# Ternary weights rounded through int16 on VectorE, and a rebuilt x stage in the tail of a Mamba and BitLinear kernel

## The chip, the cores and the metric

The kernel runs on eight cores of one Trainium2 chip. Each core takes 512 rows of one of four sequences of 1024 rows; the cores do not exchange data. The time is that of the slowest core in device microseconds, from the program's start to its end. Five engines work side by side: TensorE (matmuls and transposes), VectorE, ScalarE, GpSimd, and SyncE, which issues the DMAs. Each works its own queue in order, and semaphores tie the queues together.

## What is computed

```python
x = x + ssm(layernorm(x))     # selective scan, 16 states, 512 channels
x = x + ffn(layernorm(x))     # two BitLinear layers with an exact GELU between

def ternarize_weights(w):
    gamma = jnp.mean(jnp.abs(w))
    return jnp.sign(jnp.round(w / (gamma + EPS))) * gamma

def bitlinear(x, w):          # einsum of quantised x with ternary w
    xn = layer_norm(x)
    x_hat = absmax_quant(xn)  # clip(xn * 128 / max|xn|) * max|xn| / 128
    return einsum('bsd,od->bso', x_hat, ternarize_weights(w))
```

The two weight matrices are 512 x 2048 each. The kernel holds them as eight slabs of 128 x 2048: slabs 0 to 3 are the first matrix, 4 to 7 the second.

## The kernel before

**Lead stage.** A core needs the scan's state at its first row, so it first works through the half ahead of its own (the lead). 64 steps, one for each of 16 states and 4 channel groups, each end in one VectorE multiply that sums its product (L1305, L1308). For 48 of them TensorE makes a fill in PSUM (`by_diagonal`, L951), in three banks; for the other 16 (`POOL_STEPS`) GpSimd makes the product (`direct`, L505) and ScalarE writes the decay into the fourth bank (L686). ScalarE makes each decay (L678) at most eight ahead. Other work is set into this loop by hand: the table `AT` gives, for each piece, the step at which its engine takes it. Among these pieces are the own half's transposes, its z and its softplus (`abs_z`, `exp_z`, `one_plus`, `correction`, `positive`, `log_z`, `add_ln`, `du`), GpSimd's diagonals (`DIAG_AT`, L491), and the first weight matrix: its mean magnitude (`magnitudes`, `gamma`) and its ternary values.

**Ternary values.** GpSimd multiplies a slab by 1/gamma and adds 1.5 x 2^23 in f32 (`round_weights`, L311), in place. Then either ScalarE takes the Sign of the difference (`signs_on_act`, L316; slabs 0, 2, 4, 6), or VectorE subtracts and clips above, and clips below (`signs_on_dve`, L321 and L323; slabs 1, 3, 5, 7). The buffers `cb` first hold slabs 0 to 3, then the broadcast C, which SyncE loads once a slab's ternary values are there.

**Own stage.** For each of 64 steps TensorE makes a fill (L951 or L959), ScalarE a decay and, for twelve states, scaled copies of B (`scale_b`, L698), VectorE the scan (L1334), GpSimd or VectorE the product with C (L547, L1319), and TensorE gathers it into the output's banks `y` (L981). The last eight steps run in two halves of rows; ScalarE hands the state over between them (`carried`). ScalarE also sums the magnitudes of slabs 4 to 7 there (`magnitudes_second`, L783) and then loads the Gelu table.

**Tail.** There are four tiles of 128 rows. For each, VectorE adds the scan's output to x (`add_x`, L1354), takes the mean and variance (L1359, L1360) and centres (L1361, all in `centre_x`), takes the largest magnitude and quantises (`quantise_x`, L1366 to L1371). TensorE transposes the tile (`transpose_x`, L1091); ScalarE copies the result as f16 (`hi_x`, L826) and VectorE writes what is missing from it (`low_part`, L1395). TensorE multiplies the two parts with the first matrix (`z`, L1069, four groups of eight matmuls a tile) into the four banks of `y`. GpSimd works out the tile's scale in nine instructions on one column (`scale_x`, L568 to L576). ScalarE takes Gelu (L803), then the mean, the centring (L814) and the squares (L821); VectorE quantises (`quantise_h`, L1377 to L1389); transposes, high and low parts follow as before (L1100, L831, L1395), and the second matrix (`project`, L1117). `finish` (L1407) scales, adds x, and SyncE stores. The order of each engine's calls is written out by hand at the end of its block.

Of the kernel before, what the change touches and what calls it, by code (L numbers as in the profile page):

```python
# [5 lines left out]
ALU = mybir.AluOpType  # L6
ACT = mybir.ActivationFunctionType
AX = mybir.AxisListType
F32 = mybir.dt.float32
F16 = mybir.dt.float16  # L10

# [6 lines left out]
ROUNDER = 1.5 * 2.0 ** 23  # L18
# [8 lines left out]
def build(nc, x_own, x_lead, wx_t, wdt_t, b_dt, a_log, d_param, w_pieces, out):  # L27
# [69 lines left out]
    SIGN_BY_DVE = (1, 3, 5, 7)  # L97


    ABS_AT = (0, SPLIT // 2, SPLIT - 2, SPLIT)  # L100
# [4 lines left out]
        pe_ut0=4, pe_ut1=5, pe_ut2=5, pe_ut3=7, pe_dc0=9, pe_dc1=10, pe_dc2=13, pe_dc3=14, pe_bt=18, pe_z0=22,  # L105
# [14 lines left out]
    DIAG_AT = [None, None, 4, 4, 9, 17, 22, 27, 27, 41, 43, 56]  # L120

    with ExitStack() as ctx:
# [21 lines left out]
        minus_rounder = sb("minus_rounder", [P, 1])  # L144


        w = sb("w", [P, WP, F], F16)
        wsum = sb("wsum", [P, WP + 1])
# [96 lines left out]
        rounded = sem("rounded")  # L245
        clipped = sem("clipped")
        tern_dve = sem("tern_dve")
        tern_act = sem("tern_act")
# [37 lines left out]
        SIGN_BY_ACT = [k for k in range(WP) if k not in SIGN_BY_DVE]  # L286
        tern_of = [(tern_dve, SIGN_BY_DVE.index(k) + 1) if k in SIGN_BY_DVE else (tern_act, SIGN_BY_ACT.index(k) + 1)
                   for k in range(WP)]
# [20 lines left out]
        def round_weights(pool, k, values):  # L309

            nc.gpsimd.tensor_scalar(values, values, inv_gam[:, k // CG:k // CG + 1], ROUNDER, ALU.mult, ALU.add).then_inc(rounded, 1)  # L311

        def signs_on_act(act, k, values):

            act.wait_ge(rounded, k + 1)
            nc.scalar.activation(w[:, k], values, ACT.Sign, bias=minus_rounder[:, :]).then_inc(tern_act, 1)  # L316

        def signs_on_dve(dve, k, values):

            dve.wait_ge(rounded, k + 1)  # L320
            nc.vector.tensor_scalar(w[:, k], values, ROUNDER, 1.0, ALU.subtract, ALU.min).then_inc(clipped, 1)  # L321
            dve.wait_ge(clipped, SIGN_BY_DVE.index(k) + 1)
            nc.vector.tensor_scalar(w[:, k], w[:, k], -1.0, None, ALU.max).then_inc(tern_dve, 1)  # L323
# [21 lines left out]
        xst6 = sb("xst6", [P, TILES, 6])  # L345
# [6 lines left out]
        pchain = sem("pchain")  # L352
        x_centred = sem("x_centred")
        xq_ready = sem("xq_ready")
# [17 lines left out]
        XMEAN, XVAR, XA, XK, XMAX = range(5)  # L372
# [20 lines left out]
        with nc.Block() as block:  # L393
            @block.sync
            def _(sp):
# [44 lines left out]
            def _(pool):  # L440
# [12 lines left out]
                nc.gpsimd.memset(minus_rounder[:, :], -ROUNDER).then_inc(const_ready, 1)  # L453
                nc.gpsimd.memset(dsum[:, :, 0:1], 0.0).then_inc(const_ready, 1)
                pool.wait_ge(const_ready, 6)
# [1034 lines left out]
```

## Time and profile before

| | us |
|---|---|
| median of three runs (lowest to highest) | 257.68 (257.31 to 258.01) |
| profiled execution | 257.53 |
| its span on the slowest core, core 4 | 255.7 |
| spans of the eight cores | 252.7 to 255.7 |
| core 6, with the highest mean granted clock (1.000; core 4: 0.979) | 252.7 |
| TensorE busy, all stages | 226.9 (89%) |
| VectorE busy | 214.4 (84%) |
| ScalarE busy | 199.5 (78%) |
| GpSimd busy | 162.4 (64%) |

A busy share is a mean over the whole span. Which engine holds a stage up is seen only in that stage: in its windows, in the idle time ahead of an instruction and in what ended it.

### The profile page before, as it was taken

The numbers are of one execution on the slowest core, as the hardware profiler recorded it, in microseconds if no ns is written. First come the engines' busy times: TensorE is split into PE (matmuls) and PEld (weight loads), VectorE is DVE, ScalarE is ACT, GpSimd is POOL, SyncE is SP. The second block draws the span as 40 slices with busy tenths as digits, with TensorE's granted clock in tenths as the row PEclk, the third lists the DMA queues.
The fourth block names the chain that finished last, engine by engine and source line by source line (L and its number), as shares of the span: only waits on it lengthen the run. The fifth ranks groups of instructions, "written<-read, shape, count | busy, mean of one in ns | idle before, by whom it ended". The sixth has DMA issues, their size and how long they took to land. (4 is left out here: it accounts for less than half of the span.)

```text
span 255.7 us, 4552 instructions; the slowest of 8 cores (252.7 to 255.7 us)
## 1 busy us (share of the span) xinstructions
PE 226.9 (89%) x1574; PEld 178.2 (70%) x1574; DVE 214.4 (84%) x360; ACT 199.5 (78%) x325; POOL 162.4 (64%) x184
## 2 busy tenths in 40 slices
PE   5878569999778996999999989988999978999995
PEld 5747468777777995889897877965754534555574
DVE  3569955977999989999999999999999899879431
ACT  2349896999979999999978959989428899885210
POOL 3014796999689504998989999988368882041000
PEclk9999968999999999799999999999999999999999
DMA  6898600000053289910000000000000000001101
GB/s 154 259 337 256 205 0 0 4 5 0 3 192 137 44 287 264 331 67 0 3 3 0 3 0 0 3 0 0 5 0 0 3 1 0 0 3 40 42 37 48
DMA packets 4672, 17.47 MB, mean 68 GB/s; under 512 B 1237, under 2 KB 1493, under 8 KB 2986
## 3 DMA queue, kind: packets, MB, share of 16 engines
q1 hardware_dynamic: 4650, 17.18, 21.4%
q8 instruction: 13, 0.21, 0.4%
q14 instruction: 9, 0.07, 0.1%
HBM read 16.09 MB, written 1.09 MB: 67 GB/s over the span
## 5 line engine op out<-in xcount | busy, mean ns | idle before, releaser
L547 POOL TENSOR_TENSOR pp<-hh,cb 128x512 f32<-128x512 f32 (+1 forms) x62 | 73.4, 1216 | 21.3 <-DVE hh L1334 20.2
L678 ACT ACTIVATE w<-delta,neg_a 128x512 f32<-128x512 f32 x64 | 45.3, 722 | 6.4 <-DVE hh L1334 6.4
L981 PE MATMUL y<-ident,pp 128*128 128x128 f32 x256 | 42.8, 286 | 6.6 <-POOL pp L547 4.0
L1334 DVE TENSOR_TENSOR_SCAN hh<-w,hst,aux 128x512 f32<-128x512 f32 (+1 forms) x40 | 42.8, 1100 | 1.4 <-PE aux L951 1.1
L981 PEld LDWEIGHTS y<-ident,pp 128*128 128x128 f32 x256 | 28.7, 143 | 15.9 <-POOL pp L547 11.7
L1334 DVE TENSOR_TENSOR_SCAN hh<-w,hst,dbu 128x512 f32<-128x512 f32 (+1 forms) x32 | 37.0, 1194 | 0.6 <-PE dbu L959 0.4
L951 PE MATMUL dbu<-bs,dut 128*128 128x128 f32 x256 | 34.1, 286 | 0.9 <-DVE w L1308 0.6
L951 PEld LDWEIGHTS dbu<-bs,dut 128*128 128x128 f32 x256 | 32.2, 201 | 3.1 <-issue 2.4
L698 ACT ACTIVATE bs<-dut,bt 128x512 f32<-128x512 f32 x48 | 34.3, 721 | 0.0
L678 ACT ACTIVATE w<-dsum,neg_a 128x512 f32<-128x512 f32 x48 | 31.5, 713 | 0.0
L1069 PE MATMUL y<-w,delta 128*128 128x512 f16 x128 | 29.4, 379 | 1.5 <-DVE delta L1395 1.5
L1117 PE MATMUL aux<-w,cb 128*128 128x512 f16 (+1 forms) x128 | 26.8, 352 | 0.0
L1308 DVE SCALAR_TENSOR_TENSOR w<-w,dbu 128x512 f32<-128x512 f32 x32 | 21.4, 681 | 3.3 <-PE dbu L951 3.2
L951 PE MATMUL aux<-bs,dut 128*128 128x128 f32 x128 | 18.2, 287 | 6.4 <-DVE w L1308 4.2
L1069 PEld LDWEIGHTS y<-w,delta 128*128 128x128 f16 x128 | 12.3, 98 | 15.1 <-DVE delta L1395 2.5
L951 PEld LDWEIGHTS aux<-bs,dut 128*128 128x128 f32 x128 | 16.5, 200 | 8.9 <-issue 6.5
L505 POOL TENSOR_TENSOR pp<-work_lead,hh 128x512 f32<-128x512 f32 x16 | 20.8, 1309 | 2.4 <-DVE pp L1305 2.3
L1117 PEld LDWEIGHTS aux<-w,cb 128*128 128x128 f16 x128 | 12.5, 98 | 9.0
L959 PE MATMUL aux<-ident,bs 128*128 128x128 f32 x104 | 16.6, 274 | 0.8 <-DVE hh L1334 0.6
L831 ACT ACTIVATE cb<-y 128x512 f16<-128x512 f32 x12 | 7.0, 592 | 10.9 <-PE y L1100 10.9
L959 PE MATMUL dbu<-ident,bs 128*128 128x128 f32 x88 | 14.4, 287 | 0.2 <-ACT bs L698 0.2
L491 POOL TENSOR_TENSOR bs<-ident,bt 128x512 f32<-128x512 f32 x12 | 12.5, 1052 | 3.2 <-ACT bt L636 3.2
(186 smaller groups left out, 451.8 us busy)
## 6 DMA issues: line engine op xcount, KB each, us to landing
cb<-in_w_pieces SPq DMA_DIRECT2D x4, 1024.0 KB, 10.5
cb<-c_dram SPq DMA_DIRECT2D x4, 1024.0 KB, 6.7
xl<-in_x_lead SPq DMA_DIRECT2D x4, 256.0 KB, 4.0
xo<-in_x_own SPq DMA_DIRECT2D x2, 512.0 KB, 9.0
hh<-b_dram SPq DMA_DIRECT2D x1, 1024.0 KB, 8.1
work_lead<-in_w_pieces SPq DMA_DIRECT2D x1, 1024.0 KB, 6.9
dsum<-in_w_pieces SPq DMA_DIRECT2D x1, 1024.0 KB, 11.2
xl<-in_w_pieces SPq DMA_DIRECT2D x1, 1024.0 KB, 13.2
```

The costliest lines, as they stand in the source:

```text
L491: nc.gpsimd.tensor_tensor(lead_dg[:, j] if c == LEAD else dg[:, j % 2], ident[:, :].unsqueeze(1).to_broadcast([P, NT, P]), bt[:, c, :, n:n ...
L505: nc.gpsimd.tensor_tensor(pp[:, k % 4], work[LEAD][:, a * CH:(a + 1) * CH], b_wide[:, n - DIRECT[0]], ALU.mult).then_inc(direct_done, 1)
L547: nc.gpsimd.tensor_tensor(pp[:, r % 4, lo:hi], hh[:, r % 4, lo:hi], cb[:, n // per, n % per * CH + lo:n % per * CH + hi], ALU.mult).then_i ...
L678: nc.scalar.activation(da[:, g % DA], source, ACT.Exp, scale=neg_a[:, a, n:n + 1]).then_inc(exp_ready, 1)
L698: nc.scalar.activation(bs[:, m % BS, t * D:(t + 1) * D], dut[:, OWN, t], ACT.Copy, scale=bt[:, OWN, t, n:n + 1]).then_inc(bs_ready, 1)
L951: i = nc.tensor.matmul(fill[bank_of(f)][:, t * P:(t + 1) * P], dut[:, c, t, a * P:(a + 1) * P], lead_dg[:, j, t] if c == LEAD else dg[:, j ...
L959: i = nc.tensor.transpose(fill[bank_of(f)][:, t * P:(t + 1) * P], bs[:, m % BS, t * D + a * P:t * D + (a + 1) * P], ident[:, :])
L981: i = nc.tensor.matmul(y[:, t, a * P:(a + 1) * P], pp[:, r % 4, t * P:(t + 1) * P], ident[:, :], is_transpose=True, start=(s == 0), stop=( ...
L1069: m = nc.tensor.matmul(zb[:, k], part[:, i, a * P:(a + 1) * P], w1[:, a, k * 512:(k + 1) * 512], start=(v == 0 and a == 0), stop=(v == 1 a ...
L1117: m = nc.tensor.matmul(acc[:, cols], part[:, i % 2, q * P:(q + 1) * P], w2[:, q, cols], start=(k == 0 and v == 0 and a == 0), stop=(k == H ...
L1308: nc.vector.scalar_tensor_tensor(da[:, i % DA], da[:, i % DA], 1.0, fill[bank_of(k)], ALU.mult, ALU.mult, accum_out=hst[:, s:s + 1]).then_ ...
L1334: nc.vector.tensor_tensor_scan(hh[:, r % 4, lo:hi], da[:, (STEPS + s) % DA, lo:hi], fill[bank_of(fill_of_own[r])][:, lo:hi], hst[:, s:s + ...
```

## The change

The ternary values are made on VectorE alone. `round_on_dve` multiplies a slab by 1/gamma and writes it as int16 into the slab's final place, read as int16; `clip_weights` clips this to -1..1 and writes f16 in place. Nothing of it is left to GpSimd and ScalarE, and SyncE's load of C into a slab's buffer waits for the rounding alone. In the tail the add sums the row, ScalarE makes the negative mean, the centred tile and the squares; VectorE keeps the maximum and the quantising; GpSimd's chains use instructions with two operations. The second tile's add comes ahead of the last three scans. The last scans' gathers, the transposes and ScalarE's calls are put into another order, and ScalarE's magnitudes of slabs 4 and 5 move into the own stage. The table `AT`, `POOL_STEPS` and `DIAG_AT` get new steps.

```diff
-    POOL_STEPS = [5, 6, 7, 9, 11, 13, 15, 19, 22, 26, 34, 37, 40, 42, 54, 62]
+    POOL_STEPS = [5, 8, 9, 11, 13, 15, 16, 18, 21, 24, 32, 37, 44, 50, 55, 62]
-    ABS_AT = (0, SPLIT // 2, SPLIT - 2, SPLIT)
+    ABS_AT_STEP = {4: 24, 5: 40}
+    ABS_AT_CARRY = {6: 0, 7: 3}
-        pe_z1=22, pe_z2=22, pe_z3=26, pe_gamma=16, pe_dut0=52, pe_dut1=55, dve_r0=23, dve_z0=32, dve_r1=30, dve_z1=42,
-        dve_gamma=15, abs0=9, abs0b=1, abs1=1, abs2=6, skip_dg=51, act_lead_dut0=0, act_lead_dut1=1, act_lead_dut2=2,
-        act_lead_dut3=2, act_ut0=7, act_ut1=10, act_dc=18, act_bt=20, act_z0=26, act_e0=26, act_z1=28, act_e1=31,
-        act_ln=37, act_dut0=57, act_dut1=62, abs3=1, round0=28, round1=39, round2=42, round3=52, sign0=37, sign1=30,
-        sign2=55, sign3=53, corr0=41, corr1=42, du0=43, du1=58, ln0=37, ln1=48,
+        pe_ut0=3, pe_ut1=5, pe_ut2=6, pe_ut3=9, pe_dc0=7, pe_dc1=9, pe_dc2=13, pe_dc3=13, pe_bt=17, pe_z0=19, pe_z1=20,
+        pe_z2=23, pe_z3=26, pe_gamma=19, pe_dut0=54, pe_dut1=54, dve_r0=25, dve_z0=30, dve_r1=28, dve_z1=41,
+        dve_gamma=22, abs0=7, abs0b=16, abs1=0, abs2=8, skip_dg=31, act_lead_dut0=0, act_lead_dut1=0, act_lead_dut2=4,
+        act_lead_dut3=5, act_ut0=8, act_ut1=11, act_dc=16, act_bt=18, act_z0=23, act_e0=24, act_z1=28, act_e1=28,
+        act_ln=34, act_dut0=61, act_dut1=63, abs3=9, round0=24, round1=40, round2=42, round3=53, sign0=28, sign1=45,
+        sign2=52, sign3=60, corr0=38, corr1=41, du0=42, du1=51, ln0=34, ln1=48,
...
+        def round_on_dve(dve, k):
+            dve.wait_ge(gam_ready, 4 * (k // CG) + 4)
+            nc.vector.tensor_scalar(w_int[:, k], raw[k], inv_gam[:, k // CG:k // CG + 1], None, ALU.mult).then_inc(rounded_dve, 1)
+        def clip_weights(dve, k):
+            dve.wait_ge(*rounding_of[k])
+            nc.vector.tensor_scalar(w[:, k], w_int[:, k], 1.0, -1.0, ALU.min, ALU.max).then_inc(ternary, 1)
...
                 for g in range(CG):
-                    sp.wait_ge(*tern_of[g])
+                    sp.wait_ge(*rounding_of[g])
...
+                def centre_x(i):
+                    act.wait_ge(x1_added, i + 1)
+                    nc.scalar.activation(t[:, XNEG:XNEG + 1], t[:, XSUM:XSUM + 1], ACT.Copy, scale=-1.0 / D).then_inc(x_mean, 1)
+                    act.wait_ge(x_mean, i + 1)
+                    nc.scalar.activation(xq[:, i], xo[:, i], ACT.Identity, bias=t[:, XNEG:XNEG + 1]).then_inc(x_centred, 1)
+                def variance_x(i):
+                    nc.scalar.activation(ut[:, OWN, i], xo[:, i], ACT.Square, bias=t[:, XNEG:XNEG + 1],
+                                         accum_out=t[:, XSQ:XSQ + 1]).then_inc(x_squared, 1)
...
+                centre_x(0)
+                variance_x(0)
+                centre_x(1)
                 hi_x(0)
+                variance_x(1)
+                gelu(0, 0)
+                centre_x(2)
+                centre_x(3)
                 hi_x(1)
+                gelu(0, 1)
+                variance_x(2)
+                gelu(0, 2)
+                variance_x(3)
                 gelu(0, NB - 1)
...
                 keep_warm(dbu[:, 1], WARM_FFN)
+                gather(SECOND + EARLY + 2 - BEHIND)
+                make_fill(SECOND + EARLY + 2)
                 transpose_x(0)
...
+                transpose_x(1)
                 z(0, 2)
-                transpose_x(1)
...
-                    nc.vector.tensor_tensor(xo[:, t], y[:, t], xo[:, t], ALU.add).then_inc(x1_added, 1)
+                    nc.vector.scalar_tensor_tensor(xo[:, t], y[:, t], 1.0, xo[:, t], ALU.mult, ALU.add,
+                                                   accum_out=tiny[:, t, XSUM:XSUM + 1]).then_inc(x1_added, 1)
...
                 add_x(0)
+                scan(SECOND + EARLY)
+                scan(SECOND + EARLY + 1)
+                measure_x(0)
                 quantise_x(0)
+                add_x(1)
...
+                for r in range(SECOND + EARLY + 2, RUNS):
                     scan(r)
+                    if r == SECOND + EARLY + LOW + 1:
                         low_x(0)
                 product(RUNS - 1)
+                measure_x(1)
+                quantise_x(1)
                 add_x(2)
                 add_x(3)
+                low_x(1)
+                measure_x(2)
+                quantise_x(2)
                 gamma(1, ob[:, 1, 0:WP - CG])
+                measure_x(3)
+                quantise_x(3)
                 low_x(2)
+                round_on_dve(dve, CG)
+                clip_weights(dve, CG)
                 quantise_h(0)
                 low_x(3)
+                round_on_dve(dve, CG + 1)
+                clip_weights(dve, CG + 1)
                 quantise_h(1)
```

## Rows read from the trace of the kernel before

**Rows 1.** Windows: stretch, length, busy PE, PEld, DVE, ACT, POOL (instructions), clock, DMA.

```profile
60.00:80.00 20.00, 15.44 (x124) 14.00 (x123) 19.84 (x50) 18.14 (x26) 16.29 (x11) 1.00 0.30 106
...
190.00:210.20 20.20, 18.66 (x91) 8.74 (x89) 18.19 (x33) 17.75 (x37) 16.72 (x33) 1.00 0.00 1
...
220.00:246.00 26.00, 26.00 (x147) 15.13 (x146) 17.73 (x29) 15.04 (x25) 4.46 (x15) 1.00 0.05 21
```

**Rows 2.** VectorE's groups in the lead stage: count, busy, mean ns, idle before.

```profile
L1308 DVE SCALAR_TENSOR_TENSOR w<-w,dbu 128x512 f32<-128x512 f32 x32 | 21.4, 681 | 3.3 <-PE dbu L951 3.2
...
L321 DVE TENSOR_SCALAR w<-cb 128x2048 f16<-128x2048 f32 x2 | 2.5, 1252 | 0.0
...
L1228 DVE TENSOR_REDUCE wsum<-cb 128x1 f32<-128x1024 f32 x2 | 2.4, 1213 | 0.0
L1189 DVE TENSOR_SCALAR dut<-xl 128x1024 f32<-128x1024 f32 x2 | 2.1, 1026 | 3.0 <-ACT xl L645 3.0
L323 DVE TENSOR_SCALAR w<-w 128x2048 f16<-128x2048 f16 x2 | 1.4, 694 | 0.1
```

**Rows 3.** Waits in the own stage: total us, times, longest.

```profile
ACT w L678 <- DVE hh L1334: 6.4, 12, 1.3
```

**Rows 4.** Timeline of TensorE, tail; idle before and releaser in brackets.

```profile
185.50 1.89 PE L1069 MATMUL y<-w,delta 128*128 128x512 f16 x8
...
210.25 1.90 PE L1069 MATMUL y<-w,delta 128*128 128x512 f16 x8 [1.28 <-DVE delta L1395]
...
217.16 0.63 PE L1100 MATMUL dbu<-ident,bs 128*128 128x128 f32 x4 [0.69 <-issue]
```

**Rows 5.** The chain of waits, tail: start, us, what.

```profile
204.82 4.78 DVE bs L1389 x2
...
212.59 1.73 PE y L1069 x8
```

**Rows 6.** Timeline of VectorE, tail.

```profile
179.20 0.69 DVE L1359 BATCH_NORM_STATS2 xst<-xo 128x6 f32<-128x512 f32 x1
...
180.67 0.69 DVE L1366 TENSOR_REDUCE tiny<-dut 128x1 f32<-128x512 f32 x1
...
186.28 0.43 DVE L1319 TENSOR_TENSOR pp<-hh,cb 128x256 f32<-128x256 f32 x1
...
215.04 1.42 DVE L1389 TENSOR_SCALAR bs<-cb,tiny 128x1024 f32<-128x1024 f32 x2
```

**Rows 7.** Timeline of GpSimd, tail.

```profile
186.31 0.44 POOL L568 TENSOR_TENSOR tiny<-tiny,ln_eps 128x1 f32<-128x1 f32 x1
...
189.43 0.19 POOL L576 TENSOR_TENSOR tiny<-tiny,gam 128x1 f32<-128x1 f32 x1
...
206.65 2.40 POOL L311 TENSOR_SCALAR spare<-spare,inv_gam 128x2048 f32<-128x2048 f32 x1
```

**Rows 8.** GpSimd's groups in the lead stage, columns as in rows 2.

```profile
L505 POOL TENSOR_TENSOR pp<-work_lead,hh 128x512 f32<-128x512 f32 x16 | 20.8, 1309 | 2.4 <-DVE pp L1305 2.3
...
L311 POOL TENSOR_SCALAR cb<-cb,inv_gam 128x2048 f32<-128x2048 f32 x4 | 7.9, 1981 | 0.0
L472 POOL TENSOR_TENSOR dut<-xl,dut 128x1024 f32<-128x1024 f32 x2 | 4.7, 2372 | 2.5 <-DVE dut L1189 2.5
```

**Rows 9.** ScalarE's groups in the tail, columns as in rows 2.

```profile
L803 ACT ACTIVATE ut<-y,tiny 128x512 f32<-128x512 f32 x8 | 5.4, 682 | 0.8 <-PE y L1069 0.8
...
L316 ACT ACTIVATE w<-xl,minus_rounder 128x2048 f16<-128x2048 f32 x1 | 2.0, 2011 | 0.0
...
L803 ACT ACTIVATION_READ_ACCUMULATOR cb<-y,tiny 128x1 f32 x8 | 1.5, 194 | 0.0
```

**Rows 10.** Timeline of VectorE, lead stage.

```profile
59.28 1.37 DVE L1189 TENSOR_SCALAR dut<-xl 128x1024 f32<-128x1024 f32 x1 [3.05 <-ACT xl L645]
```

**Rows 11.** Timeline of TensorE, core 4, then core 6.

```profile
34.65 2.04 PE L951 MATMUL aux<-bs,dut 128*128 128x128 f32 x8 [2.15 <-POOL bs L491]
...
34.50 1.13 PE L951 MATMUL aux<-bs,dut 128*128 128x128 f32 x8 [1.91 <-POOL bs L491]
```

More of the change, by code:

```diff
@@ L10 @@
 F16 = mybir.dt.float16
+I16 = mybir.dt.int16
 P = 128
@@ L285, in build @@
         ABS_BY_ACT = [k for k in range(CG) if k not in ABS_BY_DVE]
-        SIGN_BY_ACT = [k for k in range(WP) if k not in SIGN_BY_DVE]
-        tern_of = [(tern_dve, SIGN_BY_DVE.index(k) + 1) if k in SIGN_BY_DVE else (tern_act, SIGN_BY_ACT.index(k) + 1)
-                   for k in range(WP)]
+        ROUND_BY_DVE = [k for k in range(WP) if k not in ROUND_BY_ACT]
+        rounding_of = [(rounded_act, ROUND_BY_ACT.index(k) + 1) if k in ROUND_BY_ACT else (rounded_dve, ROUND_BY_DVE.index(k) + 1)
+                       for k in range(WP)]
         PROD_BY_POOL = [r for r in range(RUNS) if r not in PROD_BY_DVE]
@@ L307, in z_bank, with round_on_act @@
             return y[:, channels(c, g)].rearrange("p a t -> p (a t)")
[L309 to L323, printed above, removed]
+        def round_on_dve(dve, k):
+            dve.wait_ge(gam_ready, 4 * (k // CG) + 4)
+            nc.vector.tensor_scalar(w_int[:, k], raw[k], inv_gam[:, k // CG:k // CG + 1], None, ALU.mult).then_inc(rounded_dve, 1)
+        def round_on_act(act, k):
+            act.wait_ge(gam_ready, 4 * (k // CG) + 4)
+            nc.scalar.activation(w_int[:, k], raw[k], ACT.Copy, scale=inv_gam[:, k // CG:k // CG + 1]).then_inc(rounded_act, 1)
+        def clip_weights(dve, k):
+            dve.wait_ge(*rounding_of[k])
+            nc.vector.tensor_scalar(w[:, k], w_int[:, k], 1.0, -1.0, ALU.min, ALU.max).then_inc(ternary, 1)
         TILES = NT
@@ L369, in build @@
         hmax_ready = sem("hmax_ready")
-        XMEAN, XVAR, XA, XK, XMAX = range(5)
+        XSUM, XSQ, XA, XK, XMAX, XNEG = 0, 1, 2, 3, 4, 25
         HSUM, HNEG, HSQ, HA, HK, HMAX = 5, 9, 10, 11, 12, 13
@@ L526, in _ @@
                             du(OWN, p)
-                    for j in range(CG):
-                        if i == AT[f"round{j}"]:
-                            pool.wait_ge(gam_ready, 4)
-                            round_weights(pool, j, raw[j])
                     for j, at in enumerate(DIAG_AT):
@@ L745, in _ @@
                     for j in range(CG):
-                        if j in SIGN_BY_ACT and i == AT[f"sign{j}"]:
-                            signs_on_act(act, j, raw[j])
+                        if j in ROUND_BY_ACT and i == AT[f"round{j}"]:
+                            round_on_act(act, j)
                     for p in range(PAIRS):
@@ L850, in _ @@
                 gelu(2, 1)
-                square(0)
                 gelu(2, 2)
@@ L864, in _ @@
                         hi_h(i, k)
-                        if i + 1 < TILES and k == 1:
-                            square(i + 1)
+                        if k == 1:
+                            square(i)
             @block.tensor
@@ L1059, in z @@
                         if k == 0:
-                            for j in range(ND):
-                                pe.wait_ge(*tern_of[j])
+                            pe.wait_ge(ternary, ND)
                     if k == 0:
@@ L1285, in _ @@
                     for j in range(CG):
-                        if j in SIGN_BY_DVE and i == AT[f"sign{j}"]:
-                            signs_on_dve(dve, j, raw[j])
+                        if j not in ROUND_BY_ACT and i == AT[f"round{j}"]:
+                            round_on_dve(dve, j)
+                        if i == AT[f"sign{j}"]:
+                            clip_weights(dve, j)
                     for p in range(PAIRS):
```

128 lines of the change are left out of this document (51 added, 77 removed).

## Prediction

> **What bounds the kernel now.** I read the busy time by stage first, then the chain of waits, then the timeline of each engine around the places where the chain leaves an engine. The profiled execution took 257.53 us, its span is 255.7, so 1.83 us lie around the span; the median of the runs shown, 257.68, is 0.15 above it. Sums are made against 257.53.
>
> The program has three stages with different limits. In the **lead stage** (first multiply at 32.6, last at 97.7 us) VectorE is the busiest from 60 to 80 us, 19.84 of 20.00 [rows 1]. Its waits there are small ones for TensorE's fills (3.3 us ahead of one group of 32 multiplies) and one single wait of 3.0 us for the exponential of z [rows 2]. The **own stage** (to 178.5) is VectorE's scans one after the other; ScalarE is only just ahead of them: it waited 6.4 us in all, in 12 pieces, for a scan to free a decay buffer [rows 3]. In the **tail** TensorE carries everything to the end: from 220 us it is busy without a gap, 26.00 of 26.00 [rows 1]. The chain shows where it is held up before that. Its matmuls at 210.25, idle 1.28 us before, wait for VectorE's low part [rows 4], and that stood behind two quantising instructions that took 4.78 us [rows 5]. The same two take 1.42 us for the next tile [rows 6]. What ran beside them is on GpSimd: two weight roundings, the second from 206.65 to 209.05 [rows 7]; VectorE's pair got through at 209.60, only when that had ended. From TensorE's first FFN matmul at 185.50 on, its idle pieces are this 1.28, 0.69 at 217.16 [rows 4] and two of about 0.2: 2.4 us in all.
>
> **The change in the tail.** (1) GpSimd's four roundings go, some 2 us each like those of the lead stage [rows 8], and with them the wait inside the 4.78 us: 3.4 us of VectorE. ScalarE's two Sign instructions go, 2.0 us each [rows 9]. (2) VectorE does four weight slabs instead of two. The row nearest to the new rounding (f32 in, 16-bit out, 2048 wide) is 1.25 us, that nearest to the clip (16-bit in and out) 0.69 [rows 2]; with the overlap of back to back records they cost about 1.75 together. int16 is in no row. The lower end is these rows; the upper end is one element a cycle, as the 1024-wide reduction's 1.21 makes it [rows 2]: about 2.3 us for each of the two. I take the lower end, as widths and sizes are the same: two more slabs are 3.5 us. The Trainium skill, "VectorE: DVE Perf Modes", What auto-detection actually checks, asks for 16-bit tensors, not for floats; by it, too, the sum is made with the lower ends. (3) Off VectorE go the statistics and the centring of four x tiles: from 179.20 to 180.67 they take 1.47 us, 1.4 without the last gap [rows 6], 5.6 in all. The add that now also sums keeps its 0.6 to 0.7 us: the lead's multiply with a sum takes 0.68 [rows 2]. VectorE's tail so shrinks by 3.4 + 5.6 - 3.5 = 5.5 us. (4) ScalarE gains for each tile a one-column instruction (0.2 estimated from the accumulator reads), a 512-wide Identity and a 512-wide Square with its accumulator read; Gelu of that width takes 0.68, its read 0.19 [rows 9]. That is 0.2 + 0.65 + 0.85 = 1.7, times 4 = 6.8 us, against 4.0 removed. (5) GpSimd's chain per x tile has 7 instructions for 9: from 186.31 to 189.62 [rows 7] it took 3.3 us, two steps of 0.19 and their gaps fewer make it 2.7.
>
> Now the order. Before, VectorE went from its first add's end (179.2) through statistics, quantising, five scans and a low part to the last product's end at 186.71 [rows 6]. Without the 1.4 us and with the second add (0.6) moved in, it ends 0.8 earlier. TensorE's 26 warm-up transposes still end at 182.2; a gather and a fill now stand ahead of the x transposes, so the third scan can start at 182.7, just when VectorE is ready. ScalarE's copy of the first tile stands behind the second tile's centring, which waits for the add at 182.6: copy done 184.2, low part 184.9, so the first FFN matmul starts at 184.9 instead of 185.50: **0.6 gained**. The third and fourth add end at 188.1 and 188.7, ahead of TensorE's need at 189.4. GpSimd's scale is there at 187.7; ScalarE then does one Gelu, two centrings, the second tile's copy at 190.7; VectorE, held at that low part, has it at 191.3. TensorE wants it at 192.9: 1.6 us of cover. The third tile's low part comes at 199.2, wanted at 200.2; the fourth at 206.0, wanted at 207.6 (it was 210.25). VectorE's four clips end at about 201, 208, 215.5 and 219.5; the projections want them from 216.3, 2.17 us apart (a group of eight matmuls 1.73 [rows 5], four transposes 0.44). So all of TensorE's idle pieces fall under cover: **2.4 gained**. Where the cover goes, each microsecond that a low part is late costs one. Tail: -3.0, with ends -1.0 (two idle pieces stay) and -3.6 (small latencies go too).
>
> **The change in the lead stage.** Added on VectorE: two more slabs, 3.5 us, as above. Removed: the 3.0 us wait for the exponential. VectorE asked for it at step 23 while ScalarE computed it at its step 26; now it asks at 25, ScalarE does it at 24, and the z matmuls come at 19 and 20 in place of 22. The instruction that waited also took 1.37 us beside a GpSimd rounding [rows 10]; the mean of 1.026 with its twin [rows 2] leaves 0.68 for that: 0.7 more. The waits for fills include some eight of 0.2 us late in the stage, where a fill's record is 1.13 us [rows 11] and VectorE's multiply 0.68 [rows 2]; more work on VectorE there, and GpSimd steps moved from 40, 42 and 54 to 44, 50 and 55, give TensorE that time: 1.5. ScalarE no longer waits for a weight slab before it copies the third transposed tile, so the third fill starts 0.8 earlier: 0.6. Removed in all 5.8. New: VectorE's conversions now meet GpSimd's direct products (1.31 us) and its 1024-wide ones (2.37) [rows 8]. That such pairs exclude each other is what 4.78 against 1.42 shows. GpSimd is busy about half of 57 to 95 us once its roundings are gone; following the two queues I find three or four collisions of 0.6 us: 2.0, of which I count 1.5, as GpSimd also begins later where VectorE holds it. Ends: 0, and 4.8 (eight conversions, each waiting half of a 2.37 us product half of the time). By the Trainium skill, "SBUF — State Buffer", Who interferes with whom, the loser blocks for the whole instruction; this speaks against VectorE as the place for the rounding, and the rows agree (1.37 against 0.68). Lead: -5.8 + 3.5 + 1.5 = **-0.8**.
>
> One more unknown sits here. On the slowest core TensorE's granted clock fell to half (1.2 GHz) after its idle pieces around 32 us: eight fill matmuls at 34.65 took 2.04 us; on core 6, where it stayed at 2.4, 1.13 [rows 11], and core 6's span is 3.0 us shorter. The change shortens that idle by some 0.6 us. Two fills and a half at twice the time are some 2.4 us; that the change takes the fall away on every core would give these; I count 0 and keep it for the low end.
>
> **The own stage.** Two of the four magnitudes, as wide as the Signs and about 2 us each, move from its end into steps 24 and 40 of ScalarE. Behind them on ScalarE are queued decays and the scaled B of later steps. What hides them is that ScalarE runs up to eight decays ahead of the scans and lost 6.4 us to waiting for them [rows 3], much of it behind these two steps; so they cost 0, and up to 0.5 if the stage's start is tight (all 4 without that cover). At its end two magnitudes are left, so the table load comes earlier and the new centring at 179 finds ScalarE free. SyncE waits for the rounding instead of the sign; its loads of C start earlier and nobody waits for them.
>
> **Sum:** 257.53 - 0.8 - 3.0 = 253.7 us.
>
> **The rivals.** (a) *The lock in the lead stage.* The conversions collide at the upper end, 4.8 us, and the fills' waits stay: -3.7 + 3.5 + 4.8 = +4.6, less 3.0 in the tail: 259.1 us, slower. It decides from +3.0 us in the lead on. Against it: GpSimd loses four of 2 us there and has idle pieces. (b) *int16 runs at one element a cycle.* Each slab takes 4.6 us: in the lead 4 x 2.8 = 11 us more on the bound engine, in the tail low parts 3 to 6 us late: about 270 us. Against it: the widths. (c) *ScalarE becomes the tail's limit.* The copies for the later tiles stand behind centring, Gelu and squares; if they use up the 1.6 us of cover and 2 us more, the tail gains 1.0: 255.7 us. For it: ScalarE was 17.75 of 20.20 us busy from 190 [rows 1]. (d) *The weight work was hidden anyway*: lead and tail both within 0.3: 257.3 us.
>
> **Chances.** Forecast (250.5 to 255.2) 0.68, (c) 0.12, (a) 0.11, (b) 0.04, (d) 0.05. The range 250.5 to 256.8 takes in the forecast, most of the clock's gain, and (c). Faster by over 0.3%, about the least that a measurement here tells from no change (below 256.9 us): 0.79; within: 0.06; slower: 0.15.
>
> **What would show it.** Conversions of 1.2 and 0.7 us, or 2.3; no wait of 3 us of VectorE in the lead, and a first scan near 97; quantising pairs of 1.4 us for every tile; a first FFN matmul 1.4 us earlier in the span, and no idle TensorE over 0.3 us from there to the end. I am wrong if the lead grows, if TensorE waits for a low part, or if the clock falls at a new place.

## The result and the profile after

| | before | after |
|---|---|---|
| median of four runs each on one chip (lowest to highest), us | 257.55 (257.31 to 258.01) | 254.01 (253.92 to 254.33) |
| profiled execution, us | 257.53 | 253.99 |
| its span on the slowest core | 255.7 (core 4) | 252.2 (core 5) |
| spans of the eight cores | 252.7 to 255.7 | 249.4 to 252.2 |
| TensorE, VectorE, ScalarE, GpSimd busy | 226.9, 214.4, 199.5, 162.4 | 227.1, 210.8, 197.8, 144.7 |

The changed kernel takes 0.9863 of the time (95% interval 0.9845 to 0.988): 3.5 us less, where 3.8 were forecast (253.7).

To see where the 3.5 us lie, I cut each core's timeline at five events: the first transposed du of the lead on TensorE (line 930 after, `lead_dut`), the first own scan on VectorE, the first FFN matmul, the first transposes of the hidden tile, and the last add.

| stretch, us | before, core 4 | after, core 5 | before, eight cores | after, eight cores |
|---|---|---|---|---|
| start to first transposed du | 24.32 | 24.38 | 24.02 to 25.45 | 24.18 to 25.63 |
| lead: to the first own scan | 73.52 | 72.97 | 71.01 to 73.52 | 70.23 to 72.97 |
| own stage: to the first FFN matmul | 87.66 | 87.60 | 87.24 to 87.80 | 86.97 to 87.60 |
| tail 1: to the hidden tile's transposes | 26.48 | 24.37 | 26.47 to 26.53 | 24.36 to 24.37 |
| tail 2: to the last add | 40.96 | 40.24 | 40.95 to 40.96 | 40.24 to 40.25 |

On the slowest cores +0.06 - 0.55 - 0.06 - 2.11 - 0.72 = -3.38 us. The two tail stretches are the same on all eight cores to a few hundredths; lead and own stage spread over up to 2.7 us. So the tail's gain, 2.83 us, is nearly the same on any pair of cores, and what the lead is worth can't be read from one core.

**The tail.** TensorE after, as [rows 4] (start, us, idle before and its releaser in brackets):

```profile
184.95 1.89 PE L1073 MATMUL y<-w,delta 128*128 128x512 f16 x8 [0.41 <-DVE delta L1400]
...
202.41 7.07 PE L1073 MATMUL y<-w,delta 128*128 128x512 f16 x32
209.32 0.60 PE L1104 MATMUL dbu<-ident,bs 128*128 128x128 f32 x4
...
213.64 0.60 PE L1104 MATMUL dbu<-ident,bs 128*128 128x128 f32 x4
```

The 32 matmuls from 202.41 on run through. Before, their last eight stood apart, 1.28 us idle ahead of them, and the third transposes of the hidden tile, now at 213.64, came at 217.16 after 0.69. From the first FFN matmul on no idle time is marked any more. VectorE beside it, as [rows 6]:

```profile
191.15 0.69 DVE L1400 SCALAR_TENSOR_TENSOR delta<-dbu,delta 128x512 f16<-128x512 f32 x1 [2.52 <-ACT delta L828]
...
204.53 1.42 DVE L1394 TENSOR_SCALAR bs<-cb,tiny 128x1024 f32<-128x1024 f32 x2
205.87 0.68 DVE L1400 SCALAR_TENSOR_TENSOR delta<-dbu,delta 128x512 f16<-128x512 f32 x1
...
211.46 1.42 DVE L1394 TENSOR_SCALAR bs<-cb,tiny 128x1024 f32<-128x1024 f32 x2
```

The pair of 4.78 us is 1.42, and the low part behind it (L1400) comes at 205.87, ahead of the matmul that wants it at some 207.6. Two of the windows of [rows 1], with the same columns:

```profile
60.00:80.00 20.00, 17.14 (x137) 15.69 (x136) 19.92 (x47) 18.79 (x29) 12.68 (x7) 1.00 0.29 100
190.00:210.20 20.20, 20.20 (x102) 9.94 (x100) 15.01 (x28) 17.71 (x42) 5.67 (x17) 1.00 0.01 1
```

From 190 to 210.2 TensorE is busy throughout (18.66 before), GpSimd 5.67 us in place of 16.72. In the lead VectorE remains the bound, 19.92 of 20.00.

**The lead.** VectorE's groups, as [rows 2]:

```profile
L1316 DVE SCALAR_TENSOR_TENSOR w<-w,dbu 128x512 f32<-128x512 f32 x32 | 21.1, 679 | 3.1 <-PE dbu L956 3.1
...
L313 DVE TENSOR_SCALAR w<-cb,inv_gam 128x2048 int16<-128x2048 f32 x4 | 5.5, 1383 | 0.0
L323 DVE TENSOR_SCALAR w<-w 128x2048 f16<-128x2048 int16 x4 | 3.2, 789 | 0.0
...
L1195 DVE TENSOR_SCALAR dut<-xl 128x1024 f32<-128x1024 f32 x2 | 1.4, 684 | 0.0
```

The 3.0 us wait for the exponential (now L1195) is gone. The conversions take 1.28 and 0.69 us in the tail, where GpSimd does nothing wide, so int16 costs what f16 did in [rows 2]; in the lead their means are 1.38 and 0.79, and 4 x (1.38 - 1.28 + 0.79 - 0.69) = 0.8 us is what meeting GpSimd cost VectorE. GpSimd lost some 2.5 us at such meetings (three of its instructions took 2.11, 1.77 and 2.03 us for 1.05, 1.28 and 1.05), but VectorE never waited for GpSimd's results there. But the wait for fills ahead of the largest group is 3.1 us, 3.3 before. It only sits elsewhere: before in eight pieces, most of them 0.2 us and late in the lead; now in three at its start, where TensorE runs at half speed. On core 0, where it does not, the same group waits 1.3 us. TensorE on core 5 around that place, with three idle pieces of 1.45 to 1.71 us:

```profile
26.68 0.66 PE L930 MATMUL y<-ident,work_lead 128*128 128x128 f32 x4 [1.71 <-POOL work_lead L483]
...
31.90 0.66 PE L930 MATMUL y<-ident,work_lead 128*128 128x128 f32 x4 [1.45 <-POOL work_lead L483]
34.10 2.04 PE L956 MATMUL aux<-bs,dut 128*128 128x128 f32 x8 [1.54 <-POOL bs L491]
```

Windows of TensorE after, core 5, then core 0 (length, busy time, granted clock, DMA share, GB/s):

```profile
30.00:35.00 5.00, 2.01 (x12) 0.84 0.05 18
35.00:40.00 5.00, 5.00 (x26) 0.50 0.00 0
97.00:110.00 13.00, 10.46 (x71) 0.87 0.95 296
...
35.00:40.00 5.00, 5.00 (x45) 1.00 0.00 0
97.00:110.00 13.00, 10.02 (x80) 1.00 0.69 202
```

On core 5 the granted clock is 1.2 GHz from 35 to 40 us, with 26 matmuls where core 0, at 2.4, has 45, and it falls again at the own stage's start. A fall, as I call such a stretch at 1.2 GHz, comes in the lead on all eight cores after and on seven before, and at the own stage's start on seven after and on four before. On core 0 after, the lead's fall lies ahead of 35 us, and the lead is the shortest of all, 70.23 us; so its place counts as well. The experiments show what the falls cost.

### The profile page after: what moved, and what is told of

Its sections match the earlier page's. It is cut to its first block, busy times and chain, and to the rows that moved or that the text cites. A ratio compares the mean times of both kernels' runs of the same rounds, so it can differ in the third digit from the quotient of the medians.

```text
span 252.2 us, 4545 instructions; the slowest of 8 cores (249.4 to 252.2 us)
## 1 busy us (share of the span) xinstructions
PE 227.1 (90%) x1574; PEld 178.9 (71%) x1574; DVE 210.8 (84%) x360; ACT 197.8 (78%) x337; POOL 144.7 (57%) x159
## 4 chain that ended last, share of the span: by engine, by line
PE 36%; POOL 17%; issue 4%; DVE 3%; POOLq 0%; DVEq 0%
POOL pp L543 16%; PE y L1073 11%; PE aux L1121 10%; PE y L986 5%; DVE hh L1342 2%; PE y L1104 2%; PE dbu L956 2%; PE dbu L1121 1%; PE aux L964 1%; PE dbu L301 1%; PE aux L956 1%; POOL dg L491 1%; PE dbu L1095 1%; PE dbu L1104 1%; PE dbu L964 1%
## 5 line engine op out<-in xcount | busy, mean ns | idle before, releaser
L665 ACT ACTIVATE w<-delta,neg_a 128x512 f32<-128x512 f32 x64 | 44.2, 710 | 3.3 <-DVE hh L1342 3.3
L685 ACT ACTIVATE bs<-dut,bt 128x512 f32<-128x512 f32 x48 | 33.7, 709 | 0.0
L577 POOL TENSOR_SCALAR tiny<-tiny 128x1 f32<-128x1 f32 x4 | 0.8, 190 | 38.6 <-ACT bs L809 38.6
L491 POOL TENSOR_TENSOR bs<-ident,bt 128x512 f32<-128x512 f32 x12 | 14.5, 1220 | 3.2 <-ACT bt L623 3.2
L673 ACT ACTIVATE aux<-dsum,neg_a 128x512 f32<-128x512 f32 x16 | 11.0, 685 | 5.5 <-DVE pp L1313 5.2
```

Of the source, the lines that this page charges most:

```text
L491: nc.gpsimd.tensor_tensor(lead_dg[:, j] if c == LEAD else dg[:, j % 2], ident[:, :].unsqueeze(1).to_broadcast([P, NT, P]), bt[:, c, :, n:n ...
L665: nc.scalar.activation(da[:, g % DA], source, ACT.Exp, scale=neg_a[:, a, n:n + 1]).then_inc(exp_ready, 1)
L685: nc.scalar.activation(bs[:, m % BS, t * D:(t + 1) * D], dut[:, OWN, t], ACT.Copy, scale=bt[:, OWN, t, n:n + 1]).then_inc(bs_ready, 1)
```

## The experiments

Line numbers in rows are those of each experiment's own kernel. "Stretch" means those of the table above; the tail's two had the same length on all cores in every run, within 0.06 us. Ratios are to the kernel before, run beside each experiment (257.63 to 257.88 us).

**1 to 3: the tail's two parts, alone and together.** `tail_ternary` is the kernel before with this edit, shortened:

```diff
 # slabs 4 to 7 only
-    round_weights(pool, k, raw[k])      # GpSimd
-    signs_on_act(act, k, raw[k])        # k = 4, 6
-    signs_on_dve(dve, k, raw[k])        # k = 5, 7
+    round_on_dve(dve, k)                # all four, where the change has them
+    clip_weights(dve, k)
```

> The kernel before with one part alone: slabs 4 to 7 become ternary on VectorE through int16; lead, x stage and GpSimd chains as before. Theory (GpSimd's 2048-wide roundings slow VectorE's quantising, and TensorE waits for it): the quantising pairs of L1389 in the tail fall from 4.78 and 1.42 us to 1.4 everywhere, TensorE's idle pieces of 1.28 and 0.69 us between the FFN's matmuls go, and the time falls by 1.7 to 2.4 us, to about 255.5. Rival (the weight work is hidden anyway, and the gain of the tail is the x stage's): within 0.4 us of the kernel before.

Measured 256.32 us against 257.88: ratio 0.9938 (0.9917 to 0.9959), 1.6 us. Tail 1 is 25.02 to 25.03 us (-1.45), tail 2 40.69 to 40.72 (-0.25). Its TensorE and VectorE:

```profile
204.11 7.07 PE L1078 MATMUL y<-w,delta 128*128 128x512 f16 x32
...
215.78 0.63 PE L1109 MATMUL dbu<-ident,bs 128*128 128x128 f32 x4 [0.28 <-issue]
```

```profile
206.73 1.42 DVE L1398 TENSOR_SCALAR bs<-cb,tiny 128x1024 f32<-128x1024 f32 x2
```

The theory said 1.7 to 2.4 us: the stretches' 1.70 is its lower end, the median lies just below. The pair of 4.78 is 1.42 and the 1.28 us piece is gone; of the 0.69 us piece 0.28 stays.

`tail_x` is the kernel before with the other part, told here in words; the new order of gathers and transposes and ScalarE's magnitudes at their new places belong to it:

```diff
+    centre_x, variance_x on ScalarE; add_x(1) ahead of the last scans   # x stage
+    scale_x in 7 operations, scale_h in 3                               # GpSimd
     round_weights / signs_on_act / signs_on_dve                         # unchanged
```

> The kernel before with the other part of the tail alone: mean, centring and squares of x by ScalarE, the second tile's add ahead of the end, the short GpSimd chains and the new places of the magnitudes; all eight slabs ternary as before, lead as before. Theory: the first FFN matmul starts 0.5 to 0.7 us earlier against the last own scan, the idle pieces of TensorE by the quantising stay, so 0.5 to 1.2 us are won, about 256.6. Rival: all that is won ahead of the FFN is lost again at the idle piece before the second half of the FFN (it grows by what the start gained), within 0.3 us of the kernel before.

Measured 256.29 us: ratio 0.9935 (0.9913 to 0.9957), 1.6 us, as much as the ternary part. The theory was wrong on the idle pieces: tail 1 is 24.36 to 24.37 us, as short as in the changed kernel, and tail 2 41.75 to 41.76, 0.80 longer than before; 0.3 us more come from the first FFN matmul (86.91 to 86.96 us behind the first own scan on the cores without a fall there). TensorE, VectorE and GpSimd of `tail_x`:

```profile
202.67 7.07 PE L1127 MATMUL y<-w,delta 128*128 128x512 f16 x32
...
215.56 0.63 PE L1158 MATMUL dbu<-ident,bs 128*128 128x128 f32 x4 [1.49 <-issue]
```

```profile
202.88 1.42 DVE L1446 TENSOR_SCALAR bs<-cb,tiny 128x1024 f32<-128x1024 f32 x2
...
208.11 2.34 DVE L346 TENSOR_SCALAR w<-w 128x2048 f16<-128x2048 f16 x1
```

```profile
203.04 1.30 POOL L610 TENSOR_TENSOR tiny<-tiny,mhalf 128x1 f32<-128x1 f32 x1
...
206.98 2.93 POOL L336 TENSOR_SCALAR spare<-spare,inv_gam 128x2048 f32<-128x2048 f32 x1
```

VectorE, 5.6 us of statistics lighter, reaches its quantising pair at 202.88 instead of 204.82, in a gap between two of GpSimd's roundings. The pair takes 1.42, and a GpSimd operation on one column waits for it, 1.30 us for the usual 0.55. The collision comes later, at 208.11: a clip of 0.69 takes 2.34, the second hidden tile's quantising is late, and TensorE idles 1.49 us. So the same collision cost the FFN less, at another place.

`tail_both` is both edits with the lead of the kernel before.

> Both parts of the tail, with the lead of the kernel before (its table, its ternary by GpSimd and ScalarE). Theory: the tail's 3.1 us by the trace of the changed kernel, all there without the new lead, about 254.4, and the sum of its two parts. Rival: the parts overlap (the same wait is removed twice), so this one is nearer to the better of the two parts than to their sum.

Measured 254.23 us: ratio 0.9869 (0.9841 to 0.9897). Tail 1 and 2 are those of the changed kernel (24.36 to 24.37, 40.24 to 40.26). In the profiles the parts give -1.70 and -1.32 in the two tail stretches together, both -2.83. So the sum of the parts, 3.02, is nearer than the better of them. But that the sum nearly fits is a coincidence. In tail 1 the rival holds: the parts give 1.45 and 2.11, both together 2.11, as both take away the same wait. In tail 2 they need each other: -0.25 and +0.80 alone, -0.72 together.

**4: the lead alone.** The tables of places, steps and diagonals of the change, and slabs 0 to 3 ternary on VectorE.

> The new lead alone: the new table of places and steps and slabs 0 to 3 ternary on VectorE; the tail as before. Theory: the first own scan comes 0.5 us earlier (97.35 against 97.84 us in the two profiles), of which the own stage gives 0.25 back: the time falls by 0.2 to 0.6 us, about 257.2. Rival: the 0.5 us are only where the profiled cores differ in the time that they began, and the lead is worth nothing (within 0.15 us), the slabs costing what the removed waits give.

Measured 257.12 us: ratio 0.996 (0.9945 to 0.9974), 0.7 to 1.4 us, more than the 0.2 to 0.6 of the theory. In its trace TensorE still idles where the tail of before did:

```profile
209.98 1.90 PE L1083 MATMUL y<-w,delta 128*128 128x512 f16 x8 [1.27 <-DVE delta L1411]
```

The lead took 71.46 to 72.97 us on its eight cores. That it gives something is shown, how much is not: `tail_both` has the old lead and comes out at 0.9869 against 0.9863 of the whole change. That the clock hides it is the theory of the next runs.

**5 to 8: the clock and the lead.** Idle transposes, of which the kernel has a helper, in the pieces where TensorE idles ahead of the third fill:

```diff
                 lead_dut(0)
+                keep_warm(y[:, 1], 13)
                 lead_dut(1)
 ...
                         lead_dut(2)
+                        pe.wait_ge(dut_ready, 2)
+                        keep_warm(y[:, 1], 11)
                         lead_dut(3)
+                        pe.wait_ge(dut_ready, 3)
+                        keep_warm(y[:, 0], 12)
```

> The changed kernel with 13, 11 and 12 idle transposes on TensorE ahead of the second and the fourth transposed du of the lead and behind the fourth, where it idles for 1.71, 1.45 and 1.54 us. Theory (these idle pieces bring TensorE's clock down to half for some 3.3 us at a time, between 29 and 42 us, and the half-speed fills give back what the new lead wins): granted clock 1.0 on every core up to 90 us, first own scan 70.2 us behind the first transposed du on every core (71.65 to 72.97 where it falls), and the time falls by 0.7 to 2 us against the changed kernel, about 252.5. Rival (TensorE in the lead is hidden behind VectorE's scans): the clock stays up and the first own scan stays at 71.6, time within 0.3 us of the changed kernel.

Measured 254.32 us: ratio 0.9855 (0.983 to 0.988), no gain over 0.9863. That is the rival's time, but not its reason: five cores had no fall in the lead and took 71.25 to 71.28 us where 70.2 was expected, three had one and took 72.91 to 72.92. `warm_both` adds

```diff
+                    if r == BEHIND:
+                        pe.wait_ge(dut_ready, ND + PAIRS)
+                        keep_warm(y[:, 0], 13)
                     if r >= BEHIND:
                         gather(r - BEHIND)
```

> As warm_lead, and 13 more idle transposes ahead of the first gathering of the own stage, where TensorE idles for 1.73 us and its clock falls on seven of eight cores at some 101 us. Theory: this second fall is the 0.25 us by which the own stage grew and the new waits for ScalarE there; with it gone the first FFN matmul comes 86.95 us behind the first own scan on every core (86.97 to 87.60 in the changed kernel), 0.4 us less than warm_lead, about 252.0. Rival: the own stage's growth comes from the places of the magnitudes on ScalarE, and the time is that of warm_lead.

Measured 254.49 us: ratio 0.9861 (0.9834 to 0.9888). The own stage is 86.95 to 86.98 us on every core, as the theory has it; but in `warm_lead`, without that group, seven cores had 86.93 to 86.97, so the group is not shown to be the reason. The lead is 71.25 to 71.27 us on four cores without a fall and 72.91 to 72.93 on four with one. TensorE on core 2 and core 0 of `warm_both`:

```profile
34.21 1.53 PE L301 MATMUL y<-ident 128*128 128x128 f32 x12 [1.48 <-ACT dut L656]
35.58 1.06 PE L956 MATMUL aux<-bs,dut 128*128 128x128 f32 x8
```

```profile
35.10 2.40 PE L301 MATMUL y<-ident 128*128 128x128 f32 x12 [1.48 <-ACT dut L656]
37.30 1.87 PE L956 MATMUL aux<-bs,dut 128*128 128x128 f32 x8
```

My edit was at fault: the third group waits 1.48 us for ScalarE's copy, so the idle piece stays, and the transposes then stand ahead of the fill. On core 2 the fill starts 11.0 us behind the first transposed du (35.58 less 24.55), on core 5 of the changed kernel 9.7 (34.10 less 24.38). What a lead without a fall won was lost to this, and the cores with a fall set the time. In one of the six runs the granted clock was 1.0 on all eight cores, and that run took 252.38 us, the others 254.27 to 254.60.

`before_warm` has the same four groups in the kernel before.

> The kernel before with the same four groups of idle transposes. Theory: the old lead without a fall needs 71.0 us from the first transposed du to the first own scan (core 6 of the kernel before, which had no fall), the new one 70.2; so the lead of the change is worth 0.8 us where the clock stays up, and this kernel wins 0.8 to 2 us against the kernel before, about 256.2. Rival: the old lead wins as much by the clock as the new one (both 71.0 or both 70.2), so the new lead is worth nothing with or without a fall.

Measured 257.03 us: ratio 0.9974 (0.995 to 0.9997). Seven cores had no fall in the lead and took 71.18 to 71.72 us, one had it and took 73.51, and that core sets the time. Here too the third group came late, by a wait of some 1.1 us, and the third fill with it (10.6 us behind the first transposed du, 10.1 on core 6 of the kernel before). So the old lead without a fall needs 71.0 us, by core 6, and 0.2 of the 71.2 are that delay.

No run took the median. In six of the twelve the mean granted clock was at least 0.999 on every core, and they took 256.04 to 256.35 us; in the other six one or two cores had 0.993, and they took 257.71 to 258.15. So falls on one or two cores of eight cost some 1.7 us.

`old_table` is `warm_both` with `AT`, `POOL_STEPS` and `DIAG_AT` of the kernel before, except for the places of rounding and clipping.

> As warm_both, but steps by GpSimd, diagonals and every place of the table in the lead are those of the kernel before; only the places of rounding and clipping are the new ones. It tells the table from the ternary. Theory: the two slabs more on VectorE cost 3.5 us less the waits that ScalarE's signs caused, and the table was drawn up to hide that: with the old one the first own scan comes 0.5 to 1.5 us later than in warm_both. Rival: the table is worth nothing, and the two are within 0.2 us.

Measured 261.15 us: ratio 1.0132 (1.0115 to 1.0149), slower than the kernel before and 6.7 us slower than `warm_both`; the lead takes 76.63 to 80.79 us. Both the theory's 0.5 to 1.5 us and the rival's 0.2 were far too low. VectorE's groups and timeline show why:

```profile
L313 DVE TENSOR_SCALAR w<-cb,inv_gam 128x2048 int16<-128x2048 f32 x4 | 7.9, 1976 | 0.0
```

```profile
60.25 0.69 DVE L1203 TENSOR_SCALAR dut<-xl 128x1024 f32<-128x1024 f32 x1 [3.05 <-ACT xl L632]
61.46 3.00 DVE L313 TENSOR_SCALAR w<-cb,inv_gam 128x2048 int16<-128x2048 f32 x1
```

The wait for the exponential is back, though ScalarE has no Sign any more, and the four roundings lose 7.9 - 4 x 1.28 = 2.8 us to GpSimd (0.4 in the changed kernel). So rival (a) of the prediction is real: VectorE's ternary in the old order costs the two slabs' 3.5 us and almost 3 more, and gives back nothing. In kind, that is: (a) had 4.8 us of collisions, and the roundings stand here at steps that were chosen for the other table. The clock also fell on all eight cores between 80 and 91 us, where it fell on none in `warm_both`; how much of the 6.7 us that is stays open. Without the new table the lead's side of the change does not come out.

**9: the idle pieces filled without a wait.**

```diff
                         lead_dut(2)
+                        pe.wait_ge(z_ready, 3)
+                        keep_warm(fill[2], 11)
                         lead_dut(3)
+                        keep_warm(fill[2], 12)
```

in place of those groups of `warm_both`; the first and the last group stay.

> The changed kernel with the idle transposes of warm_both, but those around the fourth transposed du go into the bank of the third lead z, which is free by then, so that no wait holds them up (in warm_both the third group waited 1.48 us for ScalarE, came behind the idle piece and put the third fill 1.3 us later). Theory: no fall on any core, first own scan 70.0 to 70.4 us behind the first transposed du on all eight (71.0 to 71.2 in the old lead without a fall), so that the new lead is worth 0.8 us after all; time 251.5 to 252.3. Rival: 71.2 us, as on the cores of warm_both without a fall, and the lead is worth nothing; time 252.5 to 253.5.

Measured **251.73 us**: ratio 0.9774 (0.9753 to 0.9795), faster than both kernels, 2.3 us below the changed one. The lead takes 70.21 to 70.25 us on all eight cores, the own stage 86.92 to 86.98. TensorE on core 6, then its windows on core 5:

```profile
33.58 1.47 PE L301 MATMUL aux<-ident 128*128 128x128 f32 x12
35.27 1.13 PE L956 MATMUL aux<-bs,dut 128*128 128x128 f32 x8 [0.21 <-POOL bs L491]
```

```profile
35.00:40.00 5.00, 5.00 (x46) 1.00 0.02 3
97.00:110.00 13.00, 10.73 (x86) 1.00 0.71 207
```

Against the 71.0 of the old lead without a fall the new one is worth 0.8 us, and the 70.23 of core 0 above says the same without any filler. On the cores whose clock was down once, from some 34 to 38 us, both leads take 71.6 us (71.56 to 71.70 before, 71.65 after): there the fall takes the lead's whole gain back. Where it was down from some 33 to 40, they take 72.87 and 73.52 before, 72.87 and 72.98 after. Between runs without a fall on any core, six of `before_warm` and the four of `warm_again`, lie 4.4 us where the whole change gave 3.5; 0.2 of the 4.4 are the delay in `before_warm`.

**10: GpSimd's wide work put back.**

```diff
+                pool.wait_ge(rounded_dve, CG + 1)
+                for k in range(3):
+                    link(nc.gpsimd.tensor_scalar(raw[CG], raw[CG], 1.0, 0.0, ALU.mult, ALU.add))
                 for i in range(TILES):
                     scale_h(i)
```

> The changed kernel with three 2048-wide fp32 operations of GpSimd put back behind the first conversion of the tail (on the slab that is then done with; their result is not used). Theory (GpSimd's wide work slows VectorE's quantising of the first hidden tile, as in the kernel before, and the low part of the last x tile queues behind it): the pair of L1394 at 204.5 us grows from 1.42 to 3 to 4.8 us, the stretch from the first FFN matmul to the first transposes of the hidden tile grows by 1.0 to 1.8 us, and 1.5 to 2.5 us are lost in all. Rival: what set the wait in the kernel before was the order on VectorE, not GpSimd; the pair stays at 1.4 and the time within 0.3 us.

Measured 256.09 us: ratio 0.9944 (0.9926 to 0.9962), 2.1 us lost; tail 1 grew by 1.2 us to 25.6, tail 2 by 0.9. VectorE, GpSimd, TensorE:

```profile
204.02 3.60 DVE L1397 TENSOR_SCALAR bs<-cb,tiny 128x1024 f32<-128x1024 f32 x2
```

```profile
200.39 6.69 POOL L586 TENSOR_SCALAR work_lead<-work_lead 128x2048 f32<-128x2048 f32 x3 [2.41 <-DVE w L313]
```

```profile
208.27 1.90 PE L1076 MATMUL y<-w,delta 128*128 128x512 f16 x8 [1.06 <-DVE delta L1403]
...
215.25 0.63 PE L1107 MATMUL dbu<-ident,bs 128*128 128x128 f32 x4 [0.75 <-issue]
```

GpSimd's work ends at 207.08, VectorE's pair at 207.62. Both idle pieces of the kernel before are back, at 1.06 and 0.75 us, though VectorE's order is the new one. By the Trainium skill, "SBUF — State Buffer", Who interferes with whom, the two engines share ports under an exclusive lock. The pair's 3.60 us against 1.42 agree, and `tail_x` shows GpSimd as the one that waits.

**11: the cover of the second tile's low part.**

```diff
                 centre_x(3)
-                hi_x(1)
                 gelu(0, 1)
                 variance_x(2)
                 gelu(0, 2)
+                hi_x(1)
                 variance_x(3)
```

> The changed kernel with ScalarE's copy of the second x tile's high part two activations later, behind the third gelu of the first tile: some 2.6 us. Theory: in the changed kernel the low part of that tile (191.15 us) ends 1.1 us ahead of the FFN matmul that wants it (192.9), so about 1.5 us of the 2.6 come out as idle time of TensorE there, and the time grows by 1.3 to 1.7 us. Rival: TensorE has other matmuls to run or the later stages have slack, within 0.3 us.

Measured 255.16 us: ratio 0.9908 (0.9888 to 0.9927), 1.15 us lost. Tail 1 grew by 1.04 us to 25.40 to 25.41. VectorE and TensorE:

```profile
193.28 0.69 DVE L1400 SCALAR_TENSOR_TENSOR delta<-dbu,delta 128x512 f16<-128x512 f32 x1 [4.56 <-ACT delta L828]
```

```profile
194.03 3.63 PE L1073 MATMUL y<-w,delta 128*128 128x512 f16 x16 [0.87 <-DVE delta L1400]
```

The low part came 2.04 us later against the first FFN matmul, not 2.6; 1.0 was covered and 1.0 lost. The expected cover of 1.1 us was right, the expected delay of the edit too large.

**12: the long chains.** Ten one-step operations for x's scale in place of seven, all behind the wait for the maximum, as the kernel before had its nine.

> The changed kernel with the chains of x's scale on GpSimd in ten operations, all behind the wait for the maximum, in place of seven. Theory: gelu waits 3.65 us for the first scale, and the chain is some 1 us longer, but the first bank that gelu must empty is wanted only 4 us later, so the time stays within 0.3 us: the short chains are worth nothing by themselves. Rival: gelu is late for the z of the second tile, or the longer chains meet the copies of the high parts on ScalarE, and 0.5 to 1.5 us are lost.

Measured 254.49 us: ratio 0.988 (0.9862 to 0.9897), 0.4 us lost. Tail 1 is unchanged, tail 2 grew by 0.44 us. ScalarE and TensorE:

```profile
188.73 0.69 ACT L794 ACTIVATE cb<-y,tiny 128x512 f32<-128x512 f32 x1 [4.12 <-POOL tiny L574]
```

```profile
214.15 0.63 PE L1107 MATMUL dbu<-ident,bs 128*128 128x128 f32 x4 [0.24 <-issue]
```

The first gelu starts 0.47 us later (0.57 in the span, 0.10 of it from the first FFN matmul). Its own reader has cover, as I thought. But ScalarE works without a gap behind it, so the third tile's copy is 0.47 late as well, VectorE is full from that tile's low part to the second hidden tile's quantising, and there the cover is nothing. The rival had the copies on ScalarE, but not this way behind them, and 0.5 us at least.

## Why the prediction was right where it was, and where not

- **GpSimd's roundings behind the 4.78 us: right.** `wide_gpsimd` brings the wait back by itself. That the x stage alone also moves the pair out of its way was not seen.
- **Idle pieces of TensorE, -2.4: right, 0.4 too small.** The two tail stretches lost 2.11 + 0.72 = 2.83 us on every core. I had counted the marked times, and the marks are short: a group of eight matmuls is recorded with 1.89 us where their pace is 1.73. Before, groups at 189.53 and 192.02 were followed after 2.00 and 2.08 us (0.6 idle, counted as 0.4), and the two large pieces are 0.16 longer each than their marks.
- **First FFN matmul 0.6 us earlier: wrong in size, 0.3.** It starts 6.33 us behind the end of the first add before (core 4), and 6.01 after (core 5). The low part ends as forecast, 5.76 us behind the add (184.9 less 179.2 is 5.7), but the matmuls start 0.25 us behind it, and the sum had nothing for this step. In the span it came 0.55 us earlier, where 1.4 was named as a sign. Against the first own scan it is 0.3 on cores without a second fall (87.24 to 87.28 before, 86.97 after) and 0.06 between the two slowest.
- **The cover of the second tile, 1.6 us: nearer to 1.0** (`hi_late`). GpSimd's chains, counted as 0.6 shorter and worth nothing, are worth about 0.4 (`long_chains`, whose chains are one operation longer than the old ones).
- **int16 at the rows of f16: right** (1.28 and 0.69 us against 1.25 and 0.69). Rival (b) falls, and with the parts' gains (d); of (c), ScalarE as the limit, only `hi_late` and `long_chains` show the beginning. Rival (a) holds in kind for the old table.
- **The lead, -0.8: right where the clock stays up, but by errors that cancel.** From the first transposed du to the first own scan it is 71.01 us on core 6 before and 70.23 on core 0 after. From the first multiply on, VectorE's busy time grew on these cores by 2.6 us (54.2 to 56.8) where 4.3 were counted (3.5 + 1.5 - 0.7), and its idle time shrank by 3.4 (8.4 to 5.0) where 5.1 were counted. Gone as forecast: the wait for the exponential (3.0) and the contention on `one_plus` (1.03 to 0.68 us each). Mis-sized: collisions, 0.8 for 1.5; and the sum had no term for `add_ln` (L1211, then L1217), which became 0.5 shorter. Put down wrongly: the late waits for fills (1.5) went, but as much came back at the stage's start (2.4 us for 1.0). On the slowest cores the lead gave 0.55.
- **The clock, counted as 0: the step that failed.** I took the shorter idle time to leave the fall as it was, or to remove it. It came on all eight cores for seven, and a second one at the own stage's start, of which I had not looked at the rows, on seven for four. On cores without these falls the stretches give 0.8 + 0.3 + 2.8 = 3.9 us, and the runs without a fall lie 4.4 apart, where 3.5 were measured with them. So this term was not 0 but +0.4 to +0.9 us. Filling the idle pieces gave 2.3 us, close to the 2.4 that I had set aside for it; that is luck, as the 2.4 were for the lead's fall alone and the 2.3 hold both.
- **The own stage, 0 to +0.5 for ScalarE's magnitudes: 0.** On the cores without a second fall the last scan ahead of the first add starts 79.60 to 79.65 us behind the first own scan, before and after.

The forecast of 253.7 for 254.01 is thus closer than its parts, by luck: the tail gave 0.4 more in idle pieces and 0.5 less at its start, the lead 0.3 less on the slowest core.

Left open: what decides on which cores the clock falls, and which of the filled pieces matter. Core 6 of the kernel before had idle pieces of 1.70, 1.45 and 1.91 us at the same place and no fall, and in `warm_lead` the second fall came on one core only, though nothing was added there.

## What to carry to other kernels

Cut each core's timeline at the same few events and compare the stretches core by core: those that agree on all cores hold the change's effect, those that scatter hold something else, here the clock. When work moves to an engine that shares its way to memory with another, its price is set by what the other does in that moment; the order of the queues decided between 0.4 and 2.8 us for the same four roundings, and between a gain and a loss for the whole. And a filler must not wait for anything that comes later than the gap which it fills.

## What was not expected of the hardware

On all eight cores of the changed kernel the granted clock went from 2.4 to 1.2 GHz amid idle pieces of 1.45 to 1.71 us with some 3.3 and 0.7 us of TensorE's work between them; with 36 idle transposes in these pieces it stayed at 2.4 on all eight. The time at stake is the 2.3 us of `warm_again`. The Trainium skill, "TensorE: Matmul & The Clock Gate", HAM oscillation — how this bites in real kernels, tells of a kernel whose TensorE waits for data after each burst of matmuls and starts every burst at the lower clock; its waits are longer than the pieces here, so this case agrees with it in kind.

A one-column operation of GpSimd took 1.30 us instead of 0.55 beside VectorE's quantising: the small engine waits too.
